# Fronts of the first layer with their first statistics one step ahead, and a reordered query/key projection loop

## The edit

In the fronts, the statistics of the first normalisation of chunk a + 2 are computed in step a (before: those of chunk a + 1), after the normalisation of chunk a + 1. On GpSimd `rstd_of(0, a + 2)` still stands behind the scatters and the scaling of `w2` in each step. The second normalisation of a chunk (`normalise(1, ...)`) moves from the end of a step to the next step, behind the turned input and `carry_over`. The maximum of the logits and its subtraction (`largest`) move from the next step to the end of the one that makes the logits, and ScalarE takes the exponential ahead of the turned input. The ranks lie in bank 7 instead of bank 6.

```diff
+def rstd_of(k, c):
+    ready, summed, done = ((stats_ready, rsum_ready, rstd_ready), (stats2_ready, rsum2_ready, rstd2_ready))[k]
+    g.wait_ge(ready, c + 1)
+    nc.gpsimd.tensor_scalar(rstd[k][:], mv[k][:, :, 1], 1e-5, None, ALU.add).then_inc(summed, 1)
+    g.wait_ge(summed, c + 1)
+    nc.gpsimd.tensor_tensor(rstd[k][:], rstd[k][:], halfneg[:], ALU.pow).then_inc(done, 1)
+
+rstd_of(0, 0)
+rstd_of(0, 1)
+for step in range(STEPS):
...
+    if live(a + 2):
+        rstd_of(0, a + 2)
+    if live(b):
+        rstd_of(1, b)
...
-            last = nc.tensor.matmul(bank[6][:, 64 + i * 32:96 + i * 32], before[:, i, :], mask[:].rearrange("p t e -> p (t e)"),
+            last = nc.tensor.matmul(bank[7][:, i * 32:32 + i * 32], before[:, i, :], mask[:].rearrange("p t e -> p (t e)"),
...
+    if live(r):
+        act.wait_ge(shifted, r + 1)
+        nc.scalar.activation(pr[:], log[:], ACT.Exp).then_inc(exp_done, 1)
     if live(a):
         act.wait_ge(trans_done, 2 * a + 1)
         if a:
             act.wait_ge(v_done, 2 * a)
         nc.scalar.activation(hT[:, 0, :], bank[0][:], ACT.Identity, bias=s["modc"][:, 0:1], scale=s["modc"][:, 2:3]).then_inc(hT_act, 1)
-    if live(r):
-        act.wait_ge(shifted, r + 1)
-        nc.scalar.activation(pr[:], log[:], ACT.Exp).then_inc(exp_done, 1)
...
+def largest(c):
+    v.wait_ge(log_done, c + 1)
+    lg = bank[6][:, 0:TILES * E0].rearrange("p (t e) -> p t e", e=E0)
+    nc.vector.tensor_reduce(mx[:], lg, AX, ALU.max).then_inc(max_ready, 1)
+    v.wait_ge(max_ready, c + 1)
+    nc.vector.tensor_tensor(log[:], lg, experts(mx[:]), ALU.subtract).then_inc(shifted, 1)
+
+def turn2(c):
+    v.wait_ge(trans2_done, 2 * c + 2)
+    if c:
+        v.wait_ge(log_done, c)
+    nc.vector.tensor_scalar(h2T[:, 1, :], bank[0][:], s["modc"][:, 7:8], s["modc"][:, 5:6], ALU.mult, ALU.add).then_inc(h2T_dve, 1)
+
...
+v.wait_ge(x_loaded[1], 16)
+stats_of(0, 1)
...
+    if live(q):
+        carry_over(q)
+    if live(c):
+        normalise(1, c)
...
-        carry_over(q)
-    if live(r):
-        v.wait_ge(log_done, r + 1)
-        lg = bank[6][:, 0:TILES * E0].rearrange("p (t e) -> p t e", e=E0)
-        nc.vector.tensor_reduce(mx[:], lg, AX, ALU.max).then_inc(max_ready, 1)
-        v.wait_ge(max_ready, r + 1)
-        nc.vector.tensor_tensor(log[:], lg, experts(mx[:]), ALU.subtract).then_inc(shifted, 1)
-    if live(q):
         positions(q)
-    if live(a + 1):
-        v.wait_ge(x_loaded[a + 1], 16)
-        stats_of(0, a + 1)
+    if live(c) and not live(b):
+        turn2(c)
...
     if live(a + 1):
         normalise(0, a + 1)
+    if live(a + 2):
+        v.wait_ge(x_loaded[a + 2], 16)
+        stats_of(0, a + 2)
...
-    if live(c):
-        v.wait_ge(trans2_done, 2 * c + 2)
-        if c:
-            v.wait_ge(log_done, c)
-        nc.vector.tensor_scalar(h2T[:, 1, :], bank[0][:], s["modc"][:, 7:8], s["modc"][:, 5:6], ALU.mult, ALU.add).then_inc(h2T_dve, 1)
+    if live(c) and live(b):
+        turn2(c)
...
-        normalise(1, b)
+    if live(c):
+        largest(c)
```

```diff
-pe.wait_ge(loaded, 48)
...
+    if live(last_c):
+        pe.wait_ge(shift_ready, last_c + 1)
...
+    if live(new):
+        if new:
+            pe.wait_ge(x3_ready, 2 * new)
...
+    if live(last_c):
+        pe.wait_ge(qt_act, 2 * last_c + 2)
+        pe.wait_ge(qt_dve, 2 * last_c + 2)
+    if live(mid):
+        if mid == 0:
+            pe.wait_ge(loaded, 48)
+        pe.wait_ge(xn_ready, mid + 1)
+        for h in range(KH):
+            for t in range(TILES):
+                last = nc.tensor.transpose(ps[:, 4 + h, t * P:(t + 1) * P], xn[:, t, h * P:(h + 1) * P], s["ident"][:])
...
+    if live(new):
+        pe.wait_ge(on_ready, new + 1)
+        for h in range(KH):
+            for t in range(TILES):
+                last = nc.tensor.transpose(ps[:, 6 + h, t * P:(t + 1) * P], o_n[:, t, h * P:(h + 1) * P], s["ident"][:])
...
+    if live(mid):
+        pe.wait_ge(hT_act, mid + 1)
+        pe.wait_ge(hT_dve, mid + 1)
+        project(mid, 0, 0)
+        project(mid, 1, 1)
+    if live(new):
+        pe.wait_ge(oT_ready, 2 * new + 2)
+        for t in range(TILES):
+            for k in range(KH):
...
+    if live(old):
+        pe.wait_ge(khi_ready, old + 1)
+        pe.wait_ge(klo_ready, old + 1)
         for g in range(GROUPS):
...
+    if live(mid):
+        pe.wait_ge(raw_ready, 4 * mid + 2)
+        pe.wait_ge(square_done, 4 * mid + 2)
+        project(mid, 2, 0)
+        project(mid, 3, 1)
+        if live(new):
+            pe.wait_ge(x3_ready, 2 * new + 2)
```

ScalarE, the end of a step up to the query copies:

```diff
+    if live(mid):
+        keep_raw(mid, 2)
+        keep_raw(mid, 3)
+        keep_v(mid, 0)
+    if live(new):
+        act.wait_ge(h4_ready, new + 1)
+        for t in range(TILES):
+            last = nc.scalar.activation(junk[:, t, :], X[:, new, t, :], ACT.Square, accum_out=ssq[:, t:t + 1])
         last.then_inc(ssq_ready, 1)
...
+    if live(mid):
+        keep_v(mid, 1)
+        act.wait_ge(headv_ready, mid + 1)
+        nc.scalar.activation(headr[:], headr[:], ACT.Sqrt).then_inc(headr_sqrt, 1)
```

```diff
+    if live(old):
+        v.wait_ge(headr_sqrt, old + 1)
+        nc.vector.reciprocal(headr[:], headr[:]).then_inc(headr_ready, 1)
+        v.wait_ge(headr_ready, old + 1)
+        v.wait_ge(raw_ready, 4 * old + 4)
+        if old:
+            v.wait_ge(prod_ready, old)
+            v.wait_ge(qsq_ready, old)
+            v.wait_ge(qlo_ready, old)
+            v.wait_ge(klo_ready, old)
+        nc.vector.tensor_tensor(by_head(qk[:]), by_head(raw[:]),
+                                merged(headr[:]).unsqueeze(2).to_broadcast([P, TILES * 2 * HEADS, HD]), ALU.mult).then_inc(qk_ready, 1)
+    if live(new):
+        v.wait_ge(o_done, new + 1)
...
+    if live(old):
+        v.wait_ge(shi_ready, old + 1)
+        nc.vector.scalar_tensor_tensor(shift[:, :, :, 1].bitcast(F32R), down[:], -1.0, shift[:, :, :, 0], ALU.mult, ALU.subtract).then_inc(shift_ready, 1)
...
+    if live(mid):
+        v.wait_ge(square_done, 4 * mid + 4)
```

GpSimd, the head of a step (before: the weighing of the queries first, the bias last):

```diff
+    if live(mid):
+        g.wait_ge(ssq_ready, mid + 1)
+        nc.gpsimd.tensor_scalar(rms[:], ssq[:], 1.0 / D, RMS_EPS, ALU.mult, ALU.add).then_inc(rms_sum, 1)
+        g.wait_ge(rms_sum, mid + 1)
+        nc.gpsimd.tensor_tensor(rms[:], rms[:], halfneg[:], ALU.pow).then_inc(rms_ready, 1)
+    if live(new):
+        nc.gpsimd.tensor_tensor(X[:, new], X[:, new], s["bo1"][:].unsqueeze(1).to_broadcast([P, TILES, D]), ALU.add).then_inc(bo_added, 1)
...
+    if live(old):
+        g.wait_ge(qk_ready, old + 1)
```

More of the change, by code:

```diff
@@ L297, in _ @@
                 g.wait_ge(const_set, 2)
-                for step in range(-1, STEPS):
-                    c = step - 4
-                    if live(c):
-                        g.wait_ge(pos_ready, c + 1)
-                        if c == 0:
+                def rstd_of(k, c):
[7 more added lines that the diff above has]
+                for step in range(STEPS):
+                    a, b, q = step, step - 1, step - 4
+                    if live(q):
+                        g.wait_ge(pos_ready, q + 1)
+                        if q == 0:
                             g.wait_ge(zero_stored, 16 * ZDMAS)
@@ L1154, in _, with project @@
             def _(pe):
-                pe.wait_ge(loaded, 48)
+                def project(c, t, b):
+                    for k in range(KH):
+                        last = nc.tensor.matmul(ps[:, b, :], hT[:, k, t * P:(t + 1) * P], wqkv[:, k, 0:2 * D], start=k == 0, stop=k == KH - 1)
+                    last.then_inc(qk_proj, 1)
                 for step in range(STEPS):
+                    new, mid, old, last_c = step, step - 1, step - 2, step - 3
                     if 2 <= step < NC + 2:
@@ L1160, in _ @@
                         pe.wait_ge(v_ready, 2 * (step - 1))
-                    c = step - 3
-                    if live(c):
-                        pe.wait_ge(shift_ready, c + 1)
+                    if live(last_c):
+                        pe.wait_ge(shift_ready, last_c + 1)
                         nc.tensor.transpose(ps[:, 3, 288:288 + P], shift[:].rearrange("p t h k -> p (t h k)"), s["ident"][:]).then_inc(st_done, 1)
[L1165 to L1168, removed]
+                    if live(new):
+                        if new:
+                            pe.wait_ge(x3_ready, 2 * new)
+                        for t in range(TILES):
+                            if t == TILES - 1 and live(last_c):
+                                pe.wait_ge(st_read, last_c + 1)
@@ L1169, in _ @@
                             for h in range(KH):
-                                last = nc.tensor.matmul(ps[:, t, h * 136:(h + 1) * 136], s["qfT"][:, step, h, t * P:(t + 1) * P], s["kvx"][:, h, :], start=True, stop=True)
-                    if live(step):
+                                last = nc.tensor.matmul(ps[:, t, h * 136:(h + 1) * 136], s["qfT"][:, new, h, t * P:(t + 1) * P], s["kvx"][:, h, :], start=True, stop=True)
                         last.then_inc(o_done, 1)
```

(139 more changed lines are left out.)

340 lines of the change are left out of this document (99 added, 241 removed).

## The computation

```python
# layer 0 ("fronts"): linear attention with decay, then the router of 8 experts
h = layernorm(x) * (1 + ca) + sa
v, k, q = h @ Wv * 0.01, sigmoid(h @ Wk + bk), sigmoid(h @ Wq + bq)
a = einsum('bntd,bnsd->bnts', q, k) * decays            # within a block of 128 tokens
kv = the decayed sum of k^T v over earlier blocks        # the "state"
x = x + ga * ((a @ v + q @ kv * decays[:, :1]) @ Wo)
h = layernorm(x) * (1 + cb) + sb
probs = softmax(h @ Wg); topv, topi = top_k(probs, 2)    # tokens are scattered by expert
# layer 1: linear attention's output, residual, then q, k, v of the softmax attention
x = x + ga * ((q_kv / denom) @ wo.T + bo)
h = rms(layernorm(x) * (1 + cb) + sb, n1_w)
q, k, v = rms(heads(h @ wq.T), qn_w), rms(heads(h @ wk.T), kn_w), heads(h @ wv.T)
```

## The kernel as it stood

| | us |
|---|---|
| median of 3 runs | 2819.27 (2815.58 to 2820.18) |
| profiled execution, its own time | 2820.29 |
| its span in the trace | 2818.3 |
| TensorE busy in the span | 2492.2 (88%) |
| VectorE busy | 902.8 (32%) |
| ScalarE busy | 1496.5 (53%) |
| GpSimd busy | 429.0 (15%) |

### One profiled run, no edit

One profiled execution on the slowest core, in us unless ns is written; L12 is line 12 of the kernel. 1 busy time (PEld: TensorE's weight loads), 2 busy tenths in 40 slices (PEclk: granted clock), 3 DMA queues, 4 the chain that ended last, 5 costly groups with the idle time before them and its releaser, 6 DMA issues. The chain is left out here.

```text
span 2818.3 us, 36358 instructions
## 1 busy us (share of the span) xinstructions
PE 2492.2 (88%) x13932; PEld 1510.9 (54%) x13932; DVE 902.8 (32%) x2004; ACT 1496.5 (53%) x2164; POOL 429.0 (15%) x449
## 2 busy tenths in 40 slices
PE   5868579996977774999999999999995999999999
PEld 3656568884545553222222222222222888888888
DVE  3545512223736663211031012012012333433332
ACT  1222112221534443999989989999994332233322
POOL 0124500004613441100100010001001000000000
PEclk8989789998978886999999999999997999999999
DMA  5932266663201225411231031001004000000000
GB/s 198 430 116 75 80 226 228 239 232 92 70 28 61 77 77 128 104 40 43 65 86 43 22 95 51 11 19 42 12 7 160 9 23 23 23 23 23 23 8 8
DMA packets 109752, 233.78 MB, mean 83 GB/s; under 512 B 17260, under 2 KB 55404, under 8 KB 106748
## 3 DMA queue, kind: packets, MB, share of 16 engines
q1 hardware_dynamic: 103436, 214.68, 23.1%
q0 software_dynamic: 6144, 16.79, 1.9%
HBM read 133.89 MB, written 97.58 MB: 82 GB/s over the span
## 5 line engine op out<-in xcount | busy, mean ns | idle before, releaser
L1643 ACT ACTIVATE sm_prob<-sm_s 128x1024 f32<-128x1024 f32 (+3 forms) x1152 | 985.4, 1133 | 48.5 <-PE sm_s L1605 42.9
L1621 PE MATMUL sm_o<-sm_prob,s_vx 128*17 128x512 f32 (+3 forms) x4608 | 570.3, 567 | 19.8 <-POOL sm_prob L1585 9.1
L1605 PEld LDWEIGHTS sm_s<-sm_qst,sm_kst 50*128 50x128 f32 x2304 | 208.7, 185 | 590.6 <-ACT sm_prob L1643 522.6
L1605 PE MATMUL sm_s<-sm_qst,sm_kst 50*128 50x512 f32 (+3 forms) x2304 | 492.6, 467 | 36.9 <-DMA sm_qst<-shT 25.1
L1585 POOL TENSOR_SCALAR_AFFINE_SELECT sm_prob<-sm_prob 128x512 f32<-128x512 f32 x128 | 84.0, 656 | 906.7 <-ACT sm_prob L1643 906.7
L1656 DVE COPY sm_o_sb<-sm_o 128x512 f32<-128x512 f32 x32 | 22.0, 688 | 582.2 <-PE sm_o L1621 582.0
L1660 DVE RECIPROCAL sm_o_n<-sm_den 128x512 f32<-128x512 f32 x32 | 107.3, 3353 | 289.8 <-DMA sm_den<-den 289.8
L1621 PEld LDWEIGHTS sm_o<-sm_prob,s_vx 128*17 128x17 f32 x4608 | 76.9, 95 | 166.7 <-issue 125.6
L1901 ACT ACTIVATE f_ha<-f_up 128x512 f32<-128x512 f32 x96 | 57.4, 598 | 170.1 <-PE f_up L1827 170.0
L744 ACT ACTIVATE ex_hid<-ex_u,ex_w 128x256 f32<-128x256 f32 x78 | 32.7, 470 | 216.3 <-PE ex_u L705 216.3
L705 PE MATMUL ex_u<-ex_xT,ex_w 128*128 128x256 f32 x624 | 143.2, 383 | 0.0
(11 more groups left out here) (305 smaller groups left out, 3668.0 us busy)
## 6 DMA issues: line engine op xcount, KB each, us to landing
xs<-l_zeros SPq DMA_DIRECT2D x16, 2176.0 KB, 49.3
ex_w<-w2s SPq DMA_DIRECT2D x39, 640.0 KB, 5.8
ex_w<-in_w SPq DMA_DIRECT2D x39, 514.0 KB, 3.8
ex_xt<-xs SPq DMA_DIRECT2D x39, 256.0 KB, 2.7
xs<-ex_y SPq DMA_DIRECT2D x39, 256.0 KB, 2.4
kT<-pq_turned SPq DMA_DIRECT2D x8, 1024.0 KB, 4.2
qT<-pq_turned SPq DMA_DIRECT2D x8, 1024.0 KB, 4.1
sm_kst<-kT SPq DMA_DIRECT2D x64, 128.0 KB, 3.3
```

The source lines that it names most:

```text
L1605: last = nc.tensor.matmul(ps_s[m % PAIRS][:, a, q0:], kst[64 * a:64 * a + 50, g % 2, pair, kc * CH + j * P:kc * CH + (j + 1) * P], qst[64 ...
L1621: last = nc.tensor.matmul(ps_o[u % 2][32 * h:32 * h + VW, q0:], vx[:, kc, j, (g * GH + h) * VW:(g * GH + h + 1) * VW], prob[:, n % RING, h ...
L1643: nc.scalar.activation(prob[:, n % RING, 2 * pair:2 * pair + 2, q0:], ps_s[(2 * n + pair) % PAIRS][:, :, q0:], ACT.Exp).then_inc(exp_done, 1)
```

## Expected

TensorE's waits in the fronts and the query/key projection were taken to lengthen the kernel, with a 29.5 us chain as the projection's new limit. 2819 - 75 gave some 2745 us; predicted 2746 us, range 2725 to 2776.

## Measured

Run time went down by 3.2%.

The changed kernel took 2727.78 us (median of 4 runs, 2724.16 to 2729.1) against 2818.26 us (median of 4): the ratio is 0.9677, 95% interval 0.9663 to 0.9692, or 90.5 us less. The profiled execution's span is 2725.9 us.

| stretch on TensorE | before, us | after, us | saved |
|---|---|---|---|
| fronts: first transposes to the experts' first transposes | 315.6 | 268.8 | 46.8 |
| end of the stage before to the projection's first matmuls | 6.9 | 2.0 | 4.9 |
| projection: its first matmuls to the softmax's first | 322.7 | 278.2 | 44.5 |

A forecast was written before the change was run, and what follows sets the result against it.

The forecast's parts named there:

- Fronts, the mechanism: Layer 0 fronts: TensorE waits 2.5 us for shifted logits and 3.0 us for the state, behind a normalisation whose rstd GpSimd computes late.
- Fronts, the sum of 40 us: Layer 0 fronts: 15 of the 16.6 us lost at the late w2, plus 5 us in each of five or so full steps.
- Projection, the start: Query/key projection: its first matmuls no longer wait for the weights, 6.7 us before; 6 us counted as gain.
- Projection, the new limit: Query/key projection: chain of output projection, residual, statistics, modulated input, squares, v copy and first matmuls' bank, estimated at 29.5 us a step.
- Projection, the sum of 35 us: Query/key projection: six steps at about 5 us each, plus 6 us at the start.
- The way to the other side: Projection: chain through ScalarE's v copy takes 45 us a step, costs about 75 us, ends near 2850 us; slower given 0.04.

## Looking back

### Why the prediction was right, and where its sizes were off

The forecast was 2746 us, made of 40 us from the fronts (the first layer's attention and router) and 35 us from the query/key projection; by its own sum, 2819 - 75, it was 2744. Measured were 2727.8 us against 2818.3, some 3 us above the lower end of the range (2725 to 2776). Both parts were too small.

**The main cause.** In both stages TensorE stood idle in every step for results that VectorE and GpSimd delivered late because of the order of their queues. The reordering took 46.8 us out of the fronts (315.6 to 268.8 us) and 49.4 us out of the projection with its start (44.5 + 4.9). With the new fronts alone the kernel was 46.7 us faster than before and the projection's step stayed at 34.4 us, so the two parts are independent and add up. For the fronts two edits that each undo a part show that the order is the cause. For the projection the same matmuls are done with less idle time (8.1 us of TensorE's idle time a step before, 4.1 after), but there the order of every engine and the use of the PSUM banks changed together, and no run separates them.

**Fronts, the mechanism: right.** The forecast said that the wait for the running state hung on a first reciprocal deviation (rstd) that GpSimd computed behind its scatters and the scaling of the experts' second weights (w2), and the wait for the logits on the place of the second normalisation and the maximum. Both waits are gone (25.7 and 12.2 us over the stage, now 0.2 and 0). With the first statistics put back in their old place the wait for the state returned at 4.3 to 4.5 us a step and the kernel was 35 us slower than the changed one; with the statistics ahead but the rest as before, the wait for the logits returned and it was 22 us slower. The two halves need each other: alone they shortened the fronts by 23 us (statistics ahead) and 8 us (the rest), together by 47.

**Fronts, the sum of 40 us: two terms too large, more left out.** In one step w2 lands late, and the forecast put the gain there at 15 of the 16.6 us of wait; it was 8.5, as 8.1 us stay. The forecast saw that the second normalisation would wait for w2, and took it to be hidden under the key/query projections; they take 7.0 us, and VectorE waited 14.0. With the w2 scaling moved behind both rstd computations that wait was gone. The other waits were put at 5 us in each of some five steps, 25 us; 21.1 came. A step with both waits lost 5.5 to 5.7 us to them, but there were only three such steps, and two waits for the logits of 2.1 and 2.5 us stood alone.

Left out was the pace. In the step that took 33.4 us before and takes 25.5, the waits make 5.7 of the 7.9 us, and the same matmuls took 27.7 us before and 25.5 after. Over the stage the clock granted to TensorE rose from 0.89 to 0.94, and the same 1056 matmuls took 10.5 us less. Before the change four matmuls right behind the 16.6 us wait for the state took 1.92 us at a granted clock of 0.50, and four of the same 5 us later 1.03 us at 0.99: the two levels of 1.2 and 2.4 GHz. The Trainium skill, "TensorE: Matmul & The Clock Gate", Part 1, states that the gate lets pulses through by how busy the engine has been recently; the rows agree. Left out too were three waits near the ends of the stage: two without a releaser (4.2 and 3.2 us, now 0 and 0.9) and one for ScalarE's copy of the keys (3.7 us, now 1.4), 8.8 us together. Some 2 us went back, in the waits for the last normalisation and for the scattered tokens. So the 40 us came within 7 of the measured 46.8 in part by luck: terms that were 10 us too large stood against 19 us that were not in the sum.

**Projection, the start: right.** 6 us were forecast for not waiting on the weights; 4.9 came.

**Projection, the new limit: wrong.** The forecast took the step to be set, at 29.5 us, by a chain through the modulated input, its squares on ScalarE and the copy of v behind them. The step is 27.3 us, and that chain does not set it: with the copy of v ahead of the squares, every second step began early, the others late, and nothing was gained (27.8 us in the mean over four steps, the kernel 89.2 us below before against 90.5 for the change). By the trace and two edits, what sets it is VectorE's queue, busy 24.4 us of each 27.3, with short waits for results that its own work sets going. TensorE waits 3.3 us in each step, because VectorE must first form the query and key rows of the chunk behind (0.9 + 3.6 us). When GpSimd's addition of the bias was moved away from that forming, it fell from 3.62 to 2.29 us, the step to 25.5 us, and the kernel was 12.3 us faster still. In that kernel TensorE did wait for the copy of v in some steps (1.34 us): in the changed kernel the copy ended 0.25 us ahead of the next step's first matmuls, so the forecast's chain is the next limit, not the first. In the changed kernel TensorE waited for that copy only once, for 3.7 us, while the pipeline filled.

**Projection, the sum of 35 us: too small.** It was six steps at about 5 us and 6 us at the start. The five steady steps gave 7.1 us each (34.4 to 27.3), 35.5 in all; the steps that fill the pipeline gave 9.8 more, the drain took back 0.8, and the start gave 4.9. Here too a part of the gain is pace, which the forecast left out: 2.7 of the 6.8 us a step (34.1 to 27.3 over four steps), at a clock of 0.94 instead of 0.84. The idle time that went away includes a wait for the modulated input (3.5 and 1.4 us in turn) that the forecast did not name beside the 5 us wait for the shift columns. Which of the moves within the projection's loop brings how much was not tried; only the whole was timed, and the limit it ends at.

**The way to the other side** was a projection step of 45 us, set by the same chain and making the kernel slower than before. No trace shows it: the longest steady step of the new order, with the copy of v moved, took 32.1 us.

### What to carry to other kernels

When a wait on TensorE is taken away, count the matmuls behind it as well: here a fifth of the fronts' gain and two fifths of the projection's per step was the same work at a faster granted clock. For a new order, add up each engine's busy time in a step and compare it with the longest chain: here the queue that was busy 24.4 of 27.3 us was the limit, and shortening one chain beside it only made the steps uneven. A load that lands at a fixed time should not stand in an in-order queue ahead of small results that others wait for; here it cost more when the work ahead of it became faster (16.6, then 24.8 us).

### What the runs showed of the hardware

A VectorE operation with both inputs in SBUF took longer beside one of GpSimd, by what was left of the GpSimd instruction. Forming the query and key rows (128x2048) took 2.29 us alone. It took 3.62 us when GpSimd's addition of the bias (2.36 us) had started 0.9 us ahead of it: 1.33 us more, with 908.27 - 906.79 = 1.48 us of the bias still to run. It took 4.36 us in a step of the run with the copy of v moved, where the bias had started 0.14 us ahead: 2.07 us more, with 2.22 us still to run. The Trainium skill, "SBUF — State Buffer", section "SBUF: two separate sides", states that the port pair shared by the two is an exclusive lock that the first to start holds for its whole instruction; the rows agree. VectorE's sums over one input beside the bias showed nothing of it: 1.21 and 1.20 us with and without.
